# A graph network's gathers: indices loaded once, issue loop written out, ring of eight slots

### What is the reference?

```python
# layer 0
h = relu(edge_attr @ W1.T + b1); w = h @ W2.T + b2          # 17 -> 96 -> 96 per edge
agg = segment_sum(w * x[src], dst)
x = layernorm(x + relu(x @ Ws.T + bs + agg @ Wn.T + bn))
# layer 1
agg = segment_max(relu(x @ Wp1 + bp1)[src], dst); h = l2norm(relu(x @ Ws1 + agg @ Wn1 + b1))
agg = segment_max(relu(h @ Wp2 + bp2)[src], dst); h = l2norm(h @ Ws2 + agg @ Wn2 + b2)
x = layernorm(x + h)
```

### What does the change do?

All indices (112 x 14 per partition) are loaded to SBUF once, in two DMAs, and SyncE no longer reloads them or waits for gathers. The ring has 8 slots. GpSimd's 336 batches are written out, without loops, with constant semaphore values and fixed addresses, and the semaphores `gathered` are shared by the three phases.

```diff
-SLOTS = 4
+SLOTS = 8
+B_FIRST = 4
...
-def b_gathers(J, k, b, h):
+def b_gathers(ph, J, k, b, h):
     n = B_PART if h == 0 else BG - B_PART
     missing = BG - b_steps(b) if h == 1 else 0
-    return J * (16 * n * (K // SLOTS)) + 16 * (n * (k // SLOTS + 1) - missing)
+    earlier = ph * (BT * n - (BG - BGL if h == 1 and k == K - 1 else 0))
+    return J * (16 * n) + 16 * (earlier + n - missing)
...
-    src_idx = sb("src_idx", [P, SLOTS, BG], I32)
+    src_idx = sb("src_idx", [P, BNB * BG], I32)
     ring = sb("ring", [P, SLOTS, BG, D])
...
-        for s in range(SLOTS):
-            sp.dma_start(src_idx[:, s, :], src[:, s * BG:(s + 1) * BG]).then_inc(idx_loaded[s], 16)
+        for s, (k0, k1) in enumerate([(0, B_FIRST), (B_FIRST, BNB)]):
+            sp.dma_start(src_idx[:, k0 * BG:k1 * BG], src[:, k0 * BG:k1 * BG]).then_inc(idx_loaded[s], 16)
...
             def body(J, k, b):
-                s = k % SLOTS
-                if not (ph == 2 and isinstance(J, int) and J == BT - 1 and k >= K - SLOTS):
-
-                    for h in range(2):
-                        sp.wait_ge(gathered[ph][s][h], b_gathers(J, k, b, h))
-                        sp.sem_inc(load_begun, 1)
-                    ahead = k - (K - SLOTS) if is_int(J, BT - 1) and k >= K - SLOTS else b + SLOTS
-                    sp.dma_start(src_idx[:, s, :], src[:, bass.ds(ahead * BG, BG)]).then_inc(idx_loaded[s], 16)
...
-            def body(J, k, b):
-                s = k % SLOTS
-                pool.wait_ge(idx_loaded[s], J * (16 * (K // SLOTS)) + 16 * (ph * BNB // SLOTS + k // SLOTS + 1))
+            for b in range(BNB):
+                s = b % SLOTS
+                if ph == 0 and b in (0, B_FIRST):
+                    pool.wait_ge(idx_loaded[0 if b == 0 else 1], 16)
 
                 pool.wait_ge(extracted, b + (ph * BNB + 1))
-                pool.sem_inc(turn_begun, 1)
                 for g in range(b_steps(b)):
                     pool.indirect_dma_start(ring[:, s, g, :], None, table,
-                                            bass.IndirectOffsetOnAxis(src_idx[:, s, g:g + 1], 0)
-                                            ).then_inc(gathered[ph][s][g >= B_PART], 16)
-
-            turns(pool, body, lambda: None)
+                                            bass.IndirectOffsetOnAxis(src_idx[:, b * BG + g:b * BG + g + 1], 0)
+                                            ).then_inc(gathered[s][g >= B_PART], 16)
```

More of the change, by code:

```diff
@@ L918, in build_by_batch @@
     ps_t, ps_o, ps_ms = ps[0:2], ps[2:4], ps[0:4]
-    idx_loaded = [sem(f"b_idx_loaded{s}") for s in range(SLOTS)]
+    idx_loaded = sem2("b_idx_loaded")
     tables_loaded, weights_loaded = sem("b_tables_loaded"), sem("b_weights_loaded")
     ea_loaded = sem2("b_ea_loaded")
-    gathered = [[[sem(f"b_gathered{ph}_{s}_{h}") for h in range(2)] for s in range(SLOTS)] for ph in range(3)]
-    turn_begun, load_begun, store_begun = sem("b_turn_begun"), sem("b_load_begun"), sem("b_store_begun")
+    gathered = [[sem(f"b_gathered{s}_{h}") for h in range(2)] for s in range(SLOTS)]
+    store_begun = sem("b_store_begun")
     prep, consts_made, consts_set, spread, table_step = (sem("b_prep"), sem("b_consts_made"), sem("b_consts_set"),
@@ L1505, in body @@
                         h, g1 = (0, B_PART) if g == 0 else (1, b_steps(b))
-                        dve.wait_ge(gathered[ph][s][h], b_gathers(J, k, b, h))
+                        dve.wait_ge(gathered[s][h], b_gathers(ph, J, k, b, h))
                         if ph == 0:
```

### Where does the old version spend its time?

How to read it: one execution, slowest core, us unless ns; L and a number is a source line. 1 busy time by engine, 2 the same in 40 slices (tenths; PEclk the granted TensorE clock), 3 DMA queues, 4 the chain that set the end, 5 groups by cost and what they waited for, 6 DMA issues and landing times.

```text
span 7536.7 us, 67188 instructions
## 1 busy us (share of the span) xinstructions
PE 3691.8 (49%) x17082; PEld 3115.9 (41%) x17082; DVE 2923.7 (39%) x7981; ACT 886.2 (12%) x2351; POOL 4861.6 (65%) x4697
## 2 busy tenths in 40 slices
PE   5777877778787842433333433442333233332333
PEld 3656666666665632333233423332222233222332
DVE  3334443444443433333333433342333343343344
ACT  1222222222222210000000000000000000000000
POOL 6666666666665557766667776657666767666665
PEclk7566666666666665565655655665555555655556
DMA  2222222222222211211222221211111212212121
GB/s 54 44 48 49 49 49 48 49 49 49 49 49 47 48 44 40 47 42 41 43 43 44 47 44 40 47 41 38 40 42 40 44 42 49 43 40 43 40 44 44
DMA packets 339477, 338.07 MB, mean 45 GB/s; under 512 B 239145, under 2 KB 241550, under 8 KB 339230
## 3 DMA queue, kind: packets, MB, share of 16 engines
q0 software_dynamic: 150048, 230.77, 15.3%
q1 hardware_dynamic: 189182, 105.01, 5.1%
HBM read 289.86 MB, written 45.56 MB: 45 GB/s over the span
## 4 chain that ended last, share of the span: by engine, by line
another core or an unknown queue 47%; PE 23%; issue 13%; DVE 9%; POOL 4%; ACT 3%; DVEq 0%; DMA 0%; SPq 0%; ACTq 0%; POOLq 0%
PE b_ps L1118 7%; PE b_ps L1111 7%; PE b_ps L1137 5%; DVE b_ring L1515 5%; POOL b_ring L1090 4%; PE b_ps L1150 1%; PE b_ps L1172 1%; PE b_ps L1160 1%; DVE b_node_new L1445 1%; DVE b_held L1409 1%; ACT b_held_in L1311 1%; PE b_ps L1162 0%; ACT b_w_sb L1300 0%; DVE b_bn L1436 0%
## 5 line engine op out<-in xcount | busy, mean ns | idle before, releaser
L1090 POOL DMA_INDIRECT b_ring<-b_m_tab,b_src_idx x3126 | 3225.5, 1032 | 1639.9 <-issue 991.9
L1090 POOL DMA_INDIRECT b_ring<-x_rows,b_src_idx x1563 | 1635.1, 1046 | 978.4 <-issue 522.2
L1137 PE MATMUL b_ps<-b_ring,b_hot 128*128 128x96 f32 x9378 | 1764.1, 374 | 186.5 <-DVE b_rows_out L1419 99.2
L1137 PEld LDWEIGHTS b_ps<-b_ring,b_hot 128*128 128x128 f32 x9378 | 1727.7, 288 | 227.0 <-DVE b_rows_out L1419 123.8
L1515 DVE SCALAR_TENSOR_TENSOR b_ring<-b_ring,b_keep_b 128x96 f32<-128x96 f32 x4353 | 1394.0, 320 | 629.7 <-issue 168.7
L1150 PE MATMUL b_ps<-b_held_in,b_hot_head 128*128 128x96 f32 x672 | 205.4, 399 | 1957.5 <-ACT b_held_in L1311 1361.8
L1150 PEld LDWEIGHTS b_ps<-b_held_in,b_hot_head 128*128 128x128 f32 x672 | 136.3, 253 | 2035.9 <-ACT b_held_in L1311 1419.9
L1118 PEld LDWEIGHTS b_ps<-b_w2a_sb,b_hT 97*128 97x128 f32 x3126 | 674.2, 307 | 410.8 <-ACT b_hT L1291 201.3
L1419 DVE TENSOR_TENSOR b_rows_out<-b_ps,b_head_add 128x96 f32<-128x96 f32 x336 | 85.5, 254 | 1901.0 <-ACT b_head_add L1315 1066.9
L1118 PE MATMUL b_ps<-b_w2a_sb,b_hT 97*128 97x96 f32 x3126 | 675.5, 394 | 131.3 <-ACT b_hT L1291 81.7
L1394 DVE TENSOR_TENSOR b_hot<-b_iota,b_end_rel 128x1792 f32<-128x1792 f32 x336 | 680.4, 2025 | 0.4 <-issue 0.2
(11 more groups left out here) (81 smaller groups left out, 2033.9 us busy)
## 6 DMA issues: line engine op xcount, KB each, us to landing
b_ring<-b_m_tab,b_src_idx POOLq DMA_INDIRECT x3126
b_ring<-x_rows,b_src_idx POOLq DMA_INDIRECT x1563
b_agg_tab<-b_rows_out SPq DMA_DIRECT2D x336, 48.0 KB
b_ea_sb<-b_ea SPq DMA_DIRECT2D x112, 136.0 KB
b_agg<-b_agg_tab SPq DMA_DIRECT2D x39, 336.0 KB
b_m_tab<-b_m_sb SPq DMA_DIRECT2D x26, 336.0 KB
b_self_tab<-b_self_out SPq DMA_DIRECT2D x26, 336.0 KB
b_self_in<-b_self_tab SPq DMA_DIRECT2D x26, 336.0 KB
```

Source lines behind the costliest of these rows:

```text
L1090: pool.indirect_dma_start(ring[:, s, g, :], None, table, bass.IndirectOffsetOnAxis(src_idx[:, s, g:g + 1], 0)).then_inc(gathered[ph][s][g ...
L1137: mm = nc.tensor.matmul(ps_agg[:, 0:D], hot[:, q, g, :], ring[:, s, g, :], start=g == 0, stop=g == b_steps(b) - 1)
```

### How long did it take before?

| | |
|---|---|
| time, median of 3 | 6457.54 us (6448.23 to 6462.13) |
| profiled execution, its span | 7536.7 us |
| PE / PEld busy | 3691.8 us (49%) / 3115.9 us (41%) |
| DVE / ACT busy | 2923.7 us (39%) / 886.2 us (12%) |
| POOL busy | 4861.6 us (65%) |
| gathers, all on POOL | 1,563 in phase 0, 3,126 in phases 1 and 2 |
| phase 0 / phases 1 and 2: first to last gather issued | 8.0 to 2618.0 us / 2689.8 to 7483.4 us |
| index loads in the loop (SPq L1033) | 332 |
| DMA engines' mean busy share, GB/s | about 0.2, 45 |
| TensorE's mean granted clock | 0.610 of full speed |

### Did it help?

New time over old: 1.0064, so slower.

The changed kernel took 6499.5 us (median of 4 runs, 6495.34 to 6501.07) against 6454.45 us before on the same occasion: a ratio of 1.0064, 95% interval 1.005 to 1.0079. It is slower by 45 us. The forecast was 6,400 us, range 6,240 to 6,490 us.

What follows compares the result with a forecast made beforehand. GpSimd issuing 4,689 gathers was taken as the bound: 5,838 us, about 430 us of longer gathers, 128 us of phase changes and a 50 us tail make 6,450 us. Measured 6,457 less about 60 us gave 6,400 us, range 6,240 to 6,490 us.

Steps and rivals of the forecast that it cites:

- 1.245 us per gather: GpSimd's issuing: 0.94 us per gather plus 0.30 us before the next; 4,689 of them make a floor of 5,838 us.
- about 430 us of long gathers: GpSimd's mean gathers of 1.032 and 1.046 us; one per batch takes 1.6 to 2.8 us, often during VectorE's one-hot.
- 128 us of phase changes: Between the phases: two changes were said to cost 128 us together, and to stay after the change.
- a tail of 50 us: End of the kernel: the work after GpSimd's last gather was put at about 50 us.
- 50 to 150 us of slot waits in the timed runs: GpSimd's waits behind TensorE's extraction and an unnamed releaser: 973 us profiled, only 50 to 150 us expected when timed.
- 60 us off for the slots and the index loads to hide: GpSimd's waits: eight slots hide bursts, loading indices once saves little beside the same waits; about 60 us less in all.
- The 0.94 and 0.30 us, the slow gather per batch and the phase changes stay: GpSimd's gather pace, its one slow gather per batch and the phase changes were taken as unchanged by the edit.
- The forecast way to a slower kernel: GpSimd's written-out stream: fetches lagging 0.02 us per gather would add 94 us, about 6,550 us; slower had chance 0.16.

### Why was the prediction wrong?

**What set the measured outcome.** GpSimd issues 4,689 gathers (indirect DMAs of 128 rows each) without a wait within a phase, and their summed duration is the time. The change took away no wait, because in the timed runs there was none, and it made the gathers longer. The profiled changed kernel has 545.8 us of gather time beyond 944 ns each; with only GpSimd's issue loop written out (from here on, the stream) it is 495.9 us. That difference, 49.9 us, is, within about 1 us, that of the two spans, 6497.7 and 6448.9 us. Of it, 24 us are longer holds by VectorE's one-hot instruction, a comparison of 128x1792 elements that runs 2.03 us once per batch and delays the gather that starts under it (492.3 against 468.3 us, most of it in the third phase, 171 against 153 us), 13 us holds in the first phase beside other VectorE work, mostly the products with the edge weights, 9 us an ordinary gather of 947 instead of 944 ns, and 4 us smaller ones. Against the profile with the ring alone at eight slots the spans differ by 42 us, and 16 to 17 us of it are these holds, so the split is good to some 8 us.

**Right: what bounds the kernel.** The prediction summed 1.245 us per gather, about 430 us of long gathers, 128 us of phase changes and a tail of 50 us to 6,450 us. With the one-hot tile cut to its first 128 of 1,792 columns, the kernel before went from 6457.28 to 6007.85 us, and the changed one, on another chip, from 6495.99 to 6017.2 us. So the holds by this one instruction cost 449 us before the change and 479 us after it; the 30 us between them are about the loss itself, 25 us on the second of these chips and 45 us in the first measurement. The phase changes are 59 us together and the tail about 32 us, so these two terms were 87 us too large, and the gathers' excess about 70 us too small (496 to 502 us in the profiles with the stream or the ring alone).

**The step that failed: 50 to 150 us of slot waits in the timed runs.** The profiled execution before showed 973 us of them, and its span was 1,079 us above the timed runs. The prediction's own sum had reached the measured time without any such wait; it still kept some, and took 60 us off for the slots and the index loads to hide. With the ring alone at eight slots the kernel took 6459.85 us, ratio 1.0005 (0.9996 to 1.0015). With the stream alone, with four slots and the index reloads kept, it took 6455.44 us, ratio 1.0003, and its profile shows 1 us of waits for a slot and 2.6 us for an index load. The profile of the kernel before with the tile cut, which keeps four slots, loop and reloads, shows one wait of 0.3 us for a slot. The profiled execution before, of 7536.7 us, also has 151 stretches of over 1 us, 446 us together, in which GpSimd, VectorE, ScalarE and TensorE all stand still; the eight other profiles with the full tile have two to four such stretches, 5 to 9 us together. The waits belonged to that one execution. In the timed runs there was nothing to hide.

**The second step: "The 0.94 and 0.30 us, the slow gather per batch and the phase changes stay".** They were taken as constants, but the slow gather's length depends on where VectorE's instruction falls in GpSimd's rhythm. In each of the eight traces with the full tile at least nine in ten gathers that start under a one-hot instruction end 0.81 to 0.82 us after it, wherever it began; a few that start just beside its start pass unheld. Here is a late start in a gather and an early one, from the timeline of the change with four slots in place of eight (start us, us, engine, instruction, idle before):

```profile
5066.53 0.95 POOL L1085 DMA_INDIRECT b_ring<-b_m_tab,b_src_idx  x1 [0.30 <-issue]
...
5067.69 2.03 DVE L1388 TENSOR_TENSOR b_hot<-b_iota,b_end_rel 128x1792 f32<-128x1792 f32 x1
...
5067.78 2.75 POOL L1085 DMA_INDIRECT b_ring<-b_m_tab,b_src_idx  x1 [0.30 <-issue]
...
5049.61 0.94 POOL L1085 DMA_INDIRECT b_ring<-b_m_tab,b_src_idx  x1 [0.30 <-issue]
5049.66 2.03 DVE L1388 TENSOR_TENSOR b_hot<-b_iota,b_end_rel 128x1792 f32<-128x1792 f32 x1
...
5050.86 1.64 POOL L1085 DMA_INDIRECT b_ring<-b_m_tab,b_src_idx  x1 [0.30 <-issue]
```

A one-hot that starts 0.05 us after a gather's start makes the next one 0.70 us longer; one that starts 1.16 us after it, in the pause before the next, makes that one 1.81 us longer. Over all 336 of them the mean hold is 1.39 us with the stream alone and 1.46 to 1.47 us in the changed kernel. Of the changed kernel's 336 one-hots, 197 start 0.9 to 1.2 us after a gather's start, the worst place, against 148 with the stream alone; in the third phase alone it is 87 against 64. In the median of phases 1 and 2 VectorE reaches this instruction 3.8 to 4.1 us after the end of GpSimd's last gather of the batch, so the place is set by the kernel's rhythm and is not spread evenly.

The Trainium skill, "SBUF — State Buffer", section "SBUF: two separate sides", says that VectorE and GpSimd share a port pair that is locked and not split: of a VectorE instruction with two SBUF inputs and a GpSimd instruction that reads SBUF, the one that starts first keeps it to its end, and the other is blocked. By that rule, the traces agree: the one-hot instruction compares two SBUF tiles, its own duration stays at 2.03 us, and it is the gather, whose row indices lie in an SBUF tile, that waits. Under "Who interferes with whom" the same page reports a probe in which a `tensor_tensor`, the kind of instruction that this is, did not stall a DMA. Here one does, by 1.4 us in the mean, and the measurement decides; whether the gather is held at its indices or at its descriptors no run shows. The page gives an end about 115 ns after VectorE's for the blocked DMA that it measured; here it is 0.82 us, nearly the whole of an ordinary gather.

**The forecast way to a slower kernel was another one.** It said that the written-out stream's instruction fetches would lag by 0.02 us per gather. With the stream written out alone the ratio is 1.0003 (0.9993 to 1.0012), and the idle time before a gather stays at 0.30 us, in the changed kernel too. No such lag is seen.

**Which part of the change.** Of the parts and pairs that were tried none does it: stream alone 1.0003, ring of eight slots alone 1.0005, stream and ring 1.0002, stream and index table (all indices loaded once, no reloads by SyncE) with four slots 1.0005 (and 1.0001 with the ring's tile left at eight slots' size). The three together give 1.0064 and, on another chip, 1.0035. Eight slots with GpSimd held to a lead of four batches leave 1.0045. So the loss needs the use of eight slots in turn, together with the index table, and neither the longer lead nor the size of the ring's tile brings it. Ring and index table without the written-out stream, and the index table alone, were not tried. With the one-hot tile cut in both kernels, both stand at 0.930 of the time before, so most of the loss comes with the holds; the 9 us by which the two cut kernels differ, on two chips, may be left without them, and the ratios are no finer than that. That the three together move VectorE's instruction into worse places is shown; by what path they do it stays open.

**The 3 ns.** The ordinary gather is 947 ns in all three profiled executions of the changed kernel and of its version with the cut tile, and 944 ns in all others, the lead of four included, whose edit changes only constants that GpSimd waits for. Over all ordinary gathers it is 9 to 10 us. Whether the kernel or the execution sets it is open: on the second chip one timed run of the changed kernel took 6483.66 us where its others took 6493 to 6497 us, and one of the lead of four took 6497.24 us where its others took 6477 to 6487 us.

### What carries over to other kernels?

Where the profiled execution is much longer than the timed ones, take its stalls out of the sum first: if busy time and fixed gaps already add up to the measured time, more buffering has nothing to hide. For a kernel paced by GpSimd's gathers, count VectorE's long instructions with two SBUF inputs against it; here 336 of 2 us cost 449 us of 6,457 us, and they are the place to gain, by making them shorter or by starting them just after a gather begins (which no run here tried). Edits that take nothing from the paced engine can move the time of such a kernel by half a per cent (here 0.35% and 0.64% on two chips), in most part by shifting where VectorE's instructions fall.

### What was not expected of the hardware?

- A gather whose start falls under the 2.03 us one-hot instruction ends 0.82 us after it, with few exceptions, and VectorE's instruction is never lengthened (2.025 us in the mean in the profile before and after, 2.10 us at most). The gather that is already running when it starts is not held: it takes 0.94 us in the early example above (in the late ones it had already ended), and of 121 such gathers in the changed kernel's profile all but one take under 1.1 us; that one, of 2.36 us, had started under another long comparison of VectorE.
- The profiled execution before ran at 7536.7 us, with 151 stretches of over 1 us in which TensorE, ScalarE, VectorE and GpSimd all stood still, while the ten others, of close relatives, ran within 0.2% of the medians of their timed runs. There is only one profile of the kernel before, so whether it would do so again is open.
- The same kernel took 6454.9 us on one chip and 6471.3 us on another, a difference a third as large as the one studied.
